# Graph attention layer on one core: Q, K and V with edges on the partitions, head scores by product and sum on VectorE

**Trace summary.** One profiled execution on the slowest core, in us unless ns is written; L12 is line 12 of the kernel. 1 busy time (PEld: TensorE's weight loads), 2 busy tenths in 40 slices (PEclk: granted clock), 3 DMA queues, 4 the chain that ended last, 5 costly groups with the idle time before them and its releaser, 6 DMA issues. The chain is left out here.

```text
span 3254.1 us, 61902 instructions
## 1 busy us (share of the span) xinstructions
PE 3061.4 (94%) x19277; PEld 2722.3 (84%) x19277; DVE 2332.0 (72%) x6659; ACT 1715.2 (53%) x3029; POOL 1680.2 (52%) x1128
## 2 busy tenths in 40 slices
PE   6999999937589999999999999999999999999996
PEld 3888888836479989999989999899989898999996
DVE  7566666544367777777777777777777777777776
ACT  1232223200046666666666666666666666666665
POOL 4455454312255555655555565555555565555552
PEclk8999999968789999999999999999999999999998
DMA  3333333167501111111111111111111111111111
GB/s 102 111 116 109 109 110 109 55 127 210 168 24 47 45 56 45 56 45 54 46 44 56 45 56 44 56 43 47 53 44 56 44 56 45 49 50 44 56 44 42
DMA packets 161483, 221.20 MB, mean 68 GB/s; under 512 B 64672, under 2 KB 114274, under 8 KB 161392
## 3 DMA queue, kind: packets, MB, share of 16 engines
q1 hardware_dynamic: 128464, 169.69, 18.2%
q0 software_dynamic: 32928, 50.34, 5.3%
HBM read 181.82 MB, written 77.82 MB: 80 GB/s over the span
## 5 line engine op out<-in xcount | busy, mean ns | idle before, releaser
L1316 ACT ACTIVATE p_a<-p_a,b_c 128x512 f32<-128x512 f32 (+1 forms) x784 | 512.6, 654 | 727.3 <-PE p_a L1249 714.7
L1363 DVE TENSOR_TENSOR a_lo<-p_a,a_hi 128x512 fp32r<-128x512 f32 (+1 forms) x784 | 537.8, 686 | 437.7 <-ACT a_hi L1322 412.4
L1263 PE MATMUL p_f<-w_hi,a_hi 128*128 128x256 f32 x3136 | 789.5, 284 | 6.4 <-DVE t_sb L1374 0.8
L1265 PE MATMUL p_f<-w_lo,a_hi 128*128 128x256 f32 x3136 | 781.9, 282 | 0.0
L1198 POOL DMA_INDIRECT z<-attn_rows,slot x392 | 397.5, 1014 | 462.4 <-ACT z L1307 340.6
L1263 PEld LDWEIGHTS p_f<-w_hi,a_hi 128*128 128x128 f32 x3136 | 590.1, 188 | 47.9 <-issue 15.8
L1244 PE MATMUL p_a<-h_hi,w_hi 128*128 128x512 f32 x1568 | 619.2, 395 | 0.7 <-ACT h_hi L1351 0.7
L1245 PE MATMUL p_a<-h_hi,w_lo 128*128 128x512 f32 x1568 | 614.4, 392 | 0.0
L1265 PEld LDWEIGHTS p_f<-w_lo,a_hi 128*128 128x128 f32 x3136 | 589.3, 188 | 28.1
L1208 POOL TENSOR_TENSOR x<-xt,be_r 128x1024 f32<-128x1024 f32 x98 | 235.7, 2405 | 528.2 <-DVE r L1478 528.2
L1268 PE MATMUL p_f<-w_hi,a_lo 128*128 128x256 f32 x3136 | 506.2, 284 | 0.0
(11 more groups left out here) (183 smaller groups left out, 5065.0 us busy)
## 6 DMA issues: line engine op xcount, KB each, us to landing
xt<-in_x_dram SPq DMA_DIRECT2D x97, 512.0 KB, 4.2
out_dram<-o SPq DMA_DIRECT2D x97, 512.0 KB, 4.7
got<-in_edge_attr_dram SPq DMA_DIRECT2D x24, 512.0 KB, 3.9
vt<-edge_rows SPq DMA_DIRECT2D x24, 512.0 KB, 5.7
fade_b<-fade_rows SPq DMA_DIRECT2D x96, 128.0 KB, 4.7
attn_rows<-y SPq DMA_DIRECT2D x24, 512.0 KB, 3.7
z<-attn_rows,slot POOLq DMA_INDIRECT x392, 2.5
key_bc<-key_row SPq DMA_DIRECT2D x24, 256.0 KB, 3.9
```

The costliest lines, as they stand in the source:

```text
L1263: pe.matmul(acc, tile, w2_hi[:, f, :], start=(f == 0 and j % 2 == 0), stop=False, skip_group_check=True)
L1265: pe.matmul(acc, tile, w2_lo[:, f, :], start=False, stop=False, skip_group_check=True)
L1316: act.activation(p_a[s][:, 0:n], p_a[s][:, 0:n], ACT.Gelu, bias=b1_c[:, f:f + 1]).then_inc(n_a32, 1)
L1363: dve.tensor_tensor(a_lo[:, s, 0:n], p_a[s][:, 0:n], a_hi[:, s, 0:n].bitcast(F32), ALU.subtract).then_inc(n_alo, 1)
```

**Starting point.**

- measured time, median of 3: 3259.38 us
- the profiled execution: its own time / its span: 3255.82 us / 3254.1 us
- busy over the whole span: PE, DVE, ACT, POOL: 3061.4, 2332.0, 1715.2, 1680.2 us
- score matmuls, first and last start: 86.8 us, 643.7 us
- score matmuls, number of instructions: 392
- granted clock of TensorE, 200 to 500 us: 1.00

**Reference program.**

```python
Q  = concat(h_n[src], h_e) @ Wq_w + Wq_b            # 12500 x 512 by 512 x 256
KV = concat(h_n[dst], h_e) @ Wkv_w + Wkv_b          # 12500 x 512 by 512 x 512
K, V = KV[:, :D], KV[:, D:]                         # each seen as (edges, 4, 64)
scores = sum(Q * K, axis=-1) / sqrt(64)             # one per edge and head
attn = softmax of scores over the edges of one src
out  = segment_sum(attn * V, src) @ Wo_w + Wo_b
h = layernorm(h_n + out); h = layernorm(h + gelu(h @ W1 + b1) @ W2 + b2)
x = layernorm(x + h)
```

**Change tried.** Q is now made with edges on the partitions, 256 columns per tile, and K and V together in one product of 512 columns per tile. Q and K/V have two PSUM banks each, used in turn by tile. Each bank is first written by ScalarE with the bias, and the matmuls add to it (start=False); four banks are cleared once by TensorE before the histogram. The scores are a product of Q and K by VectorE per tile, and a sum over 64 channels by VectorE for two tiles at a time. V is copied out by ScalarE. The factor 1/8 of the scores moves into the attention stage.

```diff
-        q_sb = sb("q_sb", [P, KD, GE])
-        qk = sb("qk", [P, KD, GE])
+        q_sb = sb("q_sb", [P, 2, D])
+        qk = sb("qk", [P, J, D])
         row = sb("row", [P, KEEP, J, ROW])
         p_t = [pb(f"p_t{i}") for i in range(2)]
-        p_q = pb("p_q")
-        p_k = pb("p_k")
-        p_v = [pb(f"p_v{i}") for i in range(2)]
+        p_q = [pb(f"p_q{i}") for i in range(2)]
+        p_kv = [pb(f"p_kv{i}") for i in range(2)]
...
-            def project(g, bank, w_hi, w_lo, col, parts, done):
-
-                u, n = g % 2, columns_of(g) * P
+            def rows_of(g, j, bank, w_hi, w_lo, parts, done):
+
+                u = g % 2
                 for i, (k, c) in enumerate(parts):
                     there = NC * g + TURNS.index(c) + 1
                     pe.wait_ge(e_hi, there)
                     pe.wait_ge(e_lo, there)
-                    hi, lo = w_hi[:, k, col:col + P], w_lo[:, k, col:col + P]
-                    pe.matmul(bank[:, 0:n], hi, in_hi[:, u, c, 0:n], start=(i == 0), stop=False)
-                    pe.matmul(bank[:, 0:n], hi, in_lo[:, u, c, 0:n], start=False, stop=False)
-                    mm = pe.matmul(bank[:, 0:n], lo, in_hi[:, u, c, 0:n], start=False, stop=(i == len(parts) - 1))
+                    hi, lo = in_hi[:, u, c, j * P:(j + 1) * P], in_lo[:, u, c, j * P:(j + 1) * P]
+                    pe.matmul(bank, hi, w_hi[:, k, :], start=False, stop=False, skip_group_check=True)
+                    pe.matmul(bank, hi, w_lo[:, k, :], start=False, stop=False, skip_group_check=True)
+                    mm = pe.matmul(bank, lo, w_hi[:, k, :], start=False, stop=(i == len(parts) - 1),
+                                   skip_group_check=True)
                 mm.then_inc(done, 1)
 
-            def values(g, i):
-
-                u = g % 2
-                if g >= 1:
-                    pe.wait_ge(e_vo, vo_count(g - 1) - 1 + i)
-                for j in range(2 * i, min(2 * i + 2, columns_of(g))):
-                    acc = p_v[i][:, (j % 2) * D:(j % 2 + 1) * D]
-                    for n, (k, c) in enumerate(((2, 4), (3, 5), (0, 2), (1, 3))):
-                        hi, lo = in_hi[:, u, c, j * P:(j + 1) * P], in_lo[:, u, c, j * P:(j + 1) * P]
-                        pe.matmul(acc, hi, wkv_hi[:, k, D:2 * D], start=(n == 0), stop=False)
-                        pe.matmul(acc, hi, wkv_lo[:, k, D:2 * D], start=False, stop=False)
-                        mm = pe.matmul(acc, lo, wkv_hi[:, k, D:2 * D], start=False, stop=(n == 3))
-                mm.then_inc(e_v, 1)
-
-            def scores(g):
-                pe.wait_ge(e_qk, 2 * g + 2)
-                pe.wait_ge(e_qs, 2 * g + 2)
-                for m in range(KD):
-                    for j in range(columns_of(g)):
-                        mm = pe.matmul(p_q[:, j * HEADS + 2 * m:j * HEADS + 2 * m + 2],
-                                       qk[:, m, j * P:(j + 1) * P], head_pick[:], start=True, stop=True)
-                mm.then_inc(e_s, 1)
+            def queries(g, j):
+                if j < columns_of(g):
+                    t = g * J + j
+                    pe.wait_ge(e_bq, t + 1)
+                    rows_of(g, j, p_q[t % 2][:, 0:D], wq_hi, wq_lo, ((0, 0), (1, 1), (2, 4), (3, 5)), e_q)
+
+            def keys_values(g, j):
+                if j < columns_of(g):
+                    t = g * J + j
+                    pe.wait_ge(e_bkv, t + 1)
+                    rows_of(g, j, p_kv[t % 2][:], wkv_hi, wkv_lo, ((2, 4), (3, 5), (0, 2), (1, 3)), e_kv)
...
+            for bank in (*p_q, *p_kv):
+                mm = pe.matmul(bank[:, 0:P], ident[:], ident[:], start=True, stop=True)
+                pe.matmul(bank[:, P:2 * P], ident[:], ident[:], start=False, stop=True, skip_group_check=True)
+                mm = pe.matmul(bank[:, 2 * P:4 * P], ident[:], tri[:].unsqueeze(1).to_broadcast([P, 2, P]),
+                               start=False, stop=True, skip_group_check=True)
+            mm.then_inc(e_clear, 1)
             for t in range(T):
                 count(t, t == 0)
                 if t >= 40 and t % 8 == 0 and (t - 40) // 8 < NC:
...
             pe.matmul(p_seen[:, 0:LOWS], ident[:], zeros[:], start=True, stop=True,
                       skip_group_check=True).then_inc(s_hist, 1)
 
-            qparts = ((0, 0), (1, 1), (2, 4), (3, 5))
-            kparts = ((2, 4), (3, 5), (0, 2), (1, 3))
+            def turn_next(g, i):
+                if g + 1 < NGE:
+                    turn(g + 1, i)
+
+            pe.wait_ge(s_wlo, 2)
             for g in range(NGE):
-                nxt = g + 1 < NGE
-                if g == 0:
-                    pe.wait_ge(s_wlo, 2)
-                else:
-                    pe.wait_ge(e_so, g)
-                project(g, p_q, wq_hi, wq_lo, 0, qparts, e_q)
-                if nxt:
-                    turn(g + 1, 0)
+                queries(g, 0)
+                turn_next(g, 0)
                 if g - 2 == W_AT[0]:
                     shift_bias(g)
+                keys_values(g, 0)
                 find_k(g, 0)
-                if g >= 1:
-                    pe.wait_ge(e_qk, 2 * g)
-                project(g, p_k, wkv_hi, wkv_lo, 0, kparts, e_k)
-                if nxt:
-                    turn(g + 1, 1)
-                pe.wait_ge(e_qs, 2 * g + 1)
-                project(g, p_q, wq_hi, wq_lo, P, qparts, e_q)
-                if nxt:
-                    turn(g + 1, 2)
+                turn_next(g, 1)
+                queries(g, 1)
+                turn_next(g, 2)
+                keys_values(g, 1)
                 find_k(g, 1)
-                pe.wait_ge(e_qk, 2 * g + 1)
-                project(g, p_k, wkv_hi, wkv_lo, P, kparts, e_k)
-                if nxt:
-                    turn(g + 1, 3)
-                values(g, 0)
-                if nxt:
-                    turn(g + 1, 4)
-                scores(g)
+                turn_next(g, 3)
+                queries(g, 2)
+                turn_next(g, 4)
+                keys_values(g, 2)
                 find_k(g, 2)
-                if columns_of(g) > 2:
-                    values(g, 1)
-                if nxt:
-                    turn(g + 1, 5)
+                turn_next(g, 5)
+                queries(g, 3)
+                keys_values(g, 3)
...
-            def q_out(g, m):
-                n = columns_of(g) * P
-                act.wait_ge(e_q, 2 * g + m + 1)
-                if g >= 1:
-                    act.wait_ge(e_qk, 2 * g - 1 + m)
-                act.activation(q_sb[:, m, 0:n], p_q[:, 0:n], ACT.Identity, bias=bq_c[:, m:m + 1]).then_inc(e_qs, 1)
-
-            def scores_out(g):
+            def query_bias(t):
+
+                if t < T:
+                    act.activation(p_q[t % 2][:, 0:D], bq_r[:], ACT.Copy).then_inc(e_bq, 1)
+
+            def query_rows(t):
+                if t < T:
+                    act.wait_ge(e_q, t + 1)
+                    if t >= 2:
+                        act.wait_ge(e_qk, t - 1)
+                    act.activation(q_sb[:, t % 2, :], p_q[t % 2][:, 0:D], ACT.Copy).then_inc(e_qs, 1)
+                    act.wait_ge(e_qs, t + 1)
+                    query_bias(t + 2)
+
+            def key_value_bias(t):
+
+                if t < T:
+                    if t >= 2:
+                        act.wait_ge(e_vo, t - 1)
+                    act.activation(p_kv[t % 2][:], bkv_r[:], ACT.Copy).then_inc(e_bkv, 1)
+
+            def value_rows(t):
+                g, j = t // J, t % J
+                b = g % KEEP
+                act.wait_ge(e_qk, t + 1)
+                if j == 0 and g >= KEEP:
+                    act.wait_ge(e_scat[b], scat_count(g - KEEP))
+                act.activation(row[:, b, j, 0:D], p_kv[t % 2][:, D:2 * D], ACT.Copy).then_inc(e_vo, 1)
+
+            def keys_out(g):
                 b, n = g % KEEP, columns_of(g)
                 if g >= KEEP:
                     act.wait_ge(e_scat[b], scat_count(g - KEEP))
                 act.activation(row[:, b, 0:n, D + HEADS:ROW], key_c[:, g * J:g * J + n].unsqueeze(2),
                                ACT.Copy).then_inc(e_id, 1)
-                act.wait_ge(e_s, g + 1)
-                act.activation(row[:, b, 0:n, D:D + HEADS],
-                               p_q[:, 0:n * HEADS].rearrange("p (j h) -> p j h", h=HEADS), ACT.Copy).then_inc(e_so, 1)
...
+            def high_next(g, i):
+                if g + 1 < NGE:
+                    high(g + 1, i)
+
+            act.wait_ge(s_small, 16 * (3 + len(columns) + len(broadcasts)))
+            act.wait_ge(e_clear, 1)
+            for t in range(2):
+                query_bias(t)
+                key_value_bias(t)
             for i in range(NC):
                 high(0, i)
             for g in range(NGE):
-                nxt = g + 1 < NGE
+                t = g * J
+                if g >= 1:
+                    value_rows(t - 1)
                 seen_k(g, 0)
-                q_out(g, 0)
-                if nxt:
-                    high(g + 1, 0)
```

(162 more changed lines are left out.)

**Outcome.** New time over old: 0.9862, so faster.

The kernel after takes 3215.15 us (median of 4 runs, 3211.15 to 3216.98) where the kernel before took 3260.02 us (4 runs, 3259.16 to 3261.66). The ratio is 0.9862, with a 95% interval of 0.9848 to 0.9876: 44.9 us, or 1.4%, faster. The profiled execution has a span of 3209.4 us and is the fastest of its four (3211.15 us), 4.0 us under their median; that of the kernel before (3255.82 us) lies 4.2 us under the median of its runs.

The account below looks back on a forecast made before the run. The prediction took TensorE's instruction stream to bound the projection loop: 1.71 us of scores leave, 2 x 0.1 us for blocks enters, net 1.5 us per group, times 24.5 is 37 us, giving 3222 us, range 3210 to 3242.

Parts of the forecast that it names:

- TensorE is the limit, and only what leaves or enters its stream counts: Projection loop: TensorE, busy 299.6 of 300 us, sets the loop's time by its instruction stream while other engines keep up.
- The large products don't change in length: TensorE, projection loop: 48 matmuls of 512 columns and 48 of 256 per group, both before and after.
- The score block holds TensorE 1.71 us per group: TensorE, projection loop: 8 score matmuls, run as 16 instructions, leave the stream and free 1.71 us per group.
- Eight blocks in place of six cost 0.2 us per group more: TensorE, projection loop: two more product blocks per group, each charged 0.1 us for its slower first step.
- The long first step: TensorE, projection loop: a block's first matmul steps 0.25 us where the next steps 0.12.
- ScalarE fills to some 12.5 of 21.5 us per group and makes no new wait: ScalarE, projection loop: new passes add 7.0 us per group, less about 1.4 removed; still under TensorE.
- The way to a slower kernel that was named: Projection loop: ScalarE's fixed order makes TensorE wait 2.5 us per group, giving 3283 us; chance of slower 0.06.
- VectorE trades like for like: VectorE, projection loop: four passes of 512 give way to four of 256 and two sums over 512, about equal.
- Clearing four banks should be hidden: Counting phase, before the projection loop: clearing the four banks should add no visible time.

**Why the prediction was right, and which term was mis-sized.**

The kernel was predicted at 3222 us, in a range of 3210 to 3242, and faster with a chance of 0.90. It took 3215.15 us where the kernel before took 3260.02: 44.9 us less, where 37 were forecast. The main cause is what was forecast: the eight two-column score matmuls per group of 512 edges left TensorE's stream, in a loop in which TensorE is busy 299 of every 300 us; they had held it for 1.71 us of each group, and a group in the steady stretch of the loop went from 23.17 to 21.46 us. Taking seven of these eight matmuls out of the kernel before, and nothing else, gave 38.7 us (3220.28 us). Putting eight such matmuls per group into the kernel after, without a wait or a reader, took the gain back (3257.18 us). Both comparisons are with 3259.00 us for the kernel before in the same round.

- "TensorE is the limit, and only what leaves or enters its stream counts." Held. It is busy 299.6 of 300 us before and 299.2 after, at full clock in both.
- "The large products don't change in length", 48 of 512 columns and 48 of 256 in a group either way. Held, nearly: a 512-column step went from 0.234 to 0.230 us and a 256-column step from 0.118 to 0.120 (means of 160 to 560 us), which is 48 x 0.004 us less and 48 x 0.002 us more per group, 0.1 us less in net.
- "The score block holds TensorE 1.71 us per group." Held. With two of its 16 instructions left it held 0.14 us, and put back into the new kernel 1.70 us. Sixteen instructions in 1.71 us are 0.107 us each, though they move two columns; the 14 that were taken out were worth 1.57 us, 0.112 each. Each of them comes with a load of its own 128x128 weights. The Trainium skill, "TensorE: Matmul & The Clock Gate", section "LDWEIGHTS (loading the stationary operand)", puts a load at its number of columns divided by 1.2 GHz, thus an estimate of 107 ns for 128 columns. By that rule the trace agrees, within 5 ns; no run here separates the load from the rest of such an instruction.
- "Eight blocks in place of six cost 0.2 us per group more." This step failed; it is the term that was mis-sized. A group of the steady stretch became 1.71 us shorter and not 1.5, and with the scores taken out of or put into both kernels the new order is 0.03 or 0.02 us per group shorter, not 0.2 longer. The long first step (0.25 us where the next takes 0.12) was read behind find matmuls, and belongs to the piece that stands in front: the K/V block that follows a Q block directly starts with a step of 0.24 us against a steady 0.23. So the blocks were the wrong thing to count. What costs is each piece that interrupts the products, six sets of transposes and four sets of find matmuls in a group, and these are as many as before. A find and a set of transposes side by side cost 0.93 us over the steady step before (312.48 to 313.64 us, less 0.23) and 0.95 after (304.14 to 305.21, less 0.12). A set of transposes alone costs 0.44 (300.00 to 300.56 before, less 0.12) and a find alone 0.49 (305.40 to 306.01 before, less 0.12). Split or joined they sum to the same, so this new order was free.
- "ScalarE fills to some 12.5 of 21.5 us per group and makes no new wait." Held, a little lower: 161 of 300 us, 54% where 58% was worked out; the copy of the scores, 0.19 us per group, which goes too, had been left out of the sum. Without any bias pass the projection part kept its length (540.8 against 540.1 us from the first product to the read of the scores), and with eight more copies per group, 4.9 us by their durations, it grew by 1.5 us in all. A steady group took 21.46 us in all three kernels. The way to a slower kernel that was named, ScalarE's fixed order holding up TensorE, had nothing to it at this load.
- "VectorE trades like for like." Held roughly: four products of 0.42 us and two sums of 0.68 make 3.0 us per group, against 0.75 x 2 + 0.69 x 2 = 2.9 before.
- "Clearing four banks should be hidden." Not refuted: the first product came at 69.7 us against 66.9, but at 68.2 in a kernel without the clearing and at 68.1 and 68.7 in two with it.

The gain was forecast 7.9 us too small. The blocks that cost nothing are 0.2 x 24.5 = 5 us of this. The remaining 3 us or so are not traced to a cause. They are no more than the spread of one kernel's runs (3211.15 to 3216.98 us after), and the attention part, which the change hardly touches, lay anywhere from 247.5 to 257.1 us over the profiles of six kernels. What makes that part vary stays open; its granted clock was 0.86 where it was shortest and 0.82 where it was longest, but nothing here says which of the two follows from the other. Open, too, is what the new arrangement gives outside of the steady groups: in the projection part as a whole it was 4.7 us shorter than the old one in the pair with scores and 1.0 us in the pair nearly without them.

**What to carry to other kernels.**

Where one engine is full, go through its stream and take the pieces that are small in work but not in time: here a reduction over 64 channels by matmul cost 0.107 us per instruction of two columns, and VectorE, 61% busy, did the same sum without making TensorE wait. An engine that isn't full may have room for more passes; the test is to add work there and see whether the loop grows, as it hardly did here with ScalarE at 73%. How much slack a pass needs in the order was not measured. To price a reordering, sum the interrupting pieces and don't count the blocks between them.

**What the runs showed of the hardware that was not expected.**

- A float32 matmul of two columns with its own 128x128 weights stands in the trace as two matmul and two weight-load instructions, and costs 2 x 0.107 us of TensorE's stream, while a float32r product of 256 columns steps 0.12 us. The two-column matmul was the dearer one.
- A product block that follows another directly has hardly a cost of a first step. In the kernel after, the first K/V matmul behind a Q block starts at 312.11 us and the next at 312.35, a step of 0.24 us against the steady 0.23; behind transposes it is 0.32.
- ScalarE could go from 54% to 73% busy in a chain of fixed order with both neighbours, and the projection part grew by 1.5 us of 540; its steady groups did not grow (21.46 us).
